# Layer 1 attention as one stream of items, with its finishing chain spread over later items

## What was changed

Layer 1 of the first three sequences becomes one stream of 144 items, one a step from step 57, without opening or draining between sequences. The links of a tile's finishing chain, in both layers, and the preparation of a finished sequence for the experts stand a whole item or more apart, by tables. The projections are cut into pieces by step and the fourth stands beside the last items. The layer 0 items are spread over 56 steps instead of 53, and mixing begins one step earlier behind ranking. The gates of the first three sequences come in single halves between items of the last. The finishing chain of the last tile and the preparation of the last sequence stand between expert chunks, and the rendezvous of three engines ahead of the experts is gone; ScalarE's loop over expert groups is unrolled. The gelu's input takes two VectorE operations instead of three, and for the first seven tiles the memory sums take products of 256 columns instead of 128, with a second addition.

```diff
-        sum_bank = bank[BANK_SUM][0:ROWS, 0:C]
+        sum_bank = bank[BANK_SUM][0:ROWS, :]
+        def sum_width(g):
+            return 2 if g <= TPB else 1
...
-        C_STEPS = range(-1, 52)
-        K_TILE1 = -2
         TICKS_TILE1 = range(18, 24)
+        C_STEPS = range(-1, 55)
+        QUICK = dict(copy=3, turn=3, divide=4, back=4, move=5, out=5, add=6, root=7, rooted=8)
+        EASY = dict(copy=3, turn=3, divide=5, back=6, move=8, out=8, add=10, root=12, rooted=13)
+        TICKS0 = ITEMS0 + EASY["rooted"]
+        def at0(n, stage):
+            return [i for i in range(1, NT) if n == H * i + H - 1 + (QUICK if i == 1 else EASY)[stage]]
...
-            j, n, total = k - C_STEPS.start, len(C_STEPS), TICKS0 - TICKS_TILE1.stop
+            j, n, total = k - C_STEPS.start, len(C_STEPS), TICKS0 + 1 - TICKS_TILE1.stop
...
-        def k_project(b):
-            return 8 * (TPB * b + TPB - 1) + 13
-        D_STEPS = 48
-        def ticks1(b, k):
-            j = k - k_project(b) - 2
-            return range(TICKS1 * j // D_STEPS, TICKS1 * (j + 1) // D_STEPS) if 0 <= j < D_STEPS else range(0)
...
+        MIX_AT, MIX_LAST = 3, 9
         def mix_steps(k):
-            return [(g, k - 8 * g - 4) for g in range(NT) if 0 <= k - 8 * g - 4 <= 9]
-        def project_steps(k):
-            return [(b, k - k_project(b)) for b in range(B) if 0 <= k - k_project(b) <= 2]
...
+            return [(g, k - 8 * g - MIX_AT) for g in range(NT) if 0 <= k - 8 * g - MIX_AT <= MIX_LAST]
+        def project_step(k, p):
+            return [b for b in range(B) if k - p == 8 * (TPB * (b + 1) - 1) + MIX_AT + MIX_LAST]
+        A1_AT = 57
+        ITEMS1, D_ITEMS = TILES * B, TILES * (B - 1)
+        K_END = A1_AT + D_ITEMS
+        EASY1 = dict(copy=3, turn=3, divide=4, back=5, move=6, out=6, add=7)
+        ALONE1 = dict(copy=3, turn=3, divide=5, back=5, move=7, out=6, add=8)
+        def at1(n, stage):
+            return [j for j in range(ITEMS1 // H)
+                    if n == H * j + H - 1 + (EASY1 if j < D_ITEMS // H - 1 else ALONE1)[stage]]
+        PREPARE = dict(stats=8, root=9, norm=10, turn=(11, 11), copy=(12, 12), logits=12, router=13, exp=14, top=15)
+        PREPARE2 = dict(stats=8, root=10, norm=11, turn=(15, 16), copy=(17, 18), logits=23, router=25, exp=27, top=28)
+        def preparing(n, stage, f=None):
+            b, m = divmod(n, TILES)
+            at = (PREPARE2 if b == B - 1 else PREPARE)[stage]
+            return [b - 1] if 0 < b and m == (at if f is None else at[f]) and n < ITEMS1 else []
...
+        GATES = {0: (0, 0, 0), 1: (0, 0, 1), 7: (0, 1, 0), 8: (0, 1, 1), 9: (1, 0, 0), 17: (1, 0, 1),
+                 24: (1, 1, 0), 25: (1, 1, 1), 31: (2, 0, 0), 32: (2, 0, 1), 33: (2, 1, 0), 39: (2, 1, 1)}
+        def gating(n):
+            return [GATES[n - D_ITEMS]] if n - D_ITEMS in GATES else []
+        CH = FCH
+        LAST = {"turn": 1, "divide": 6, "back": 5, "move": 9, "out": 8, "add": 13, "root": 15, "norm": 18,
+                "turn0": 17, "copy0": 22, "turn1": 21, "copy1": 26, "logits": 25, "router": 30, "exp": CH + 1,
+                "top": CH + 4, "gates0": CH + 5, "gated0": CH + 10, "gates1": CH + 10, "gated1": CH + 15,
+                "gates2": CH + 15, "gated2": CH + 20, "gates3": CH + 20, "gated3": CH + 25}
...
+                w = sum_width(g)
+                for r in range(0, RING, w):
+                    ins = pe.matmul(sum_bank[:, 0:C * w], ident[0:ROWS, 0:ROWS],
+                                    G[0:ROWS, c, r:r + w, C:2 * C] if w > 1 else G[0:ROWS, c, r, C:2 * C],
+                                    start=(c == 0 and r == 0), stop=(c == 3 and r + w == RING))
...
             for k in range(K_FIRST, K_END):
-                b1 = max(0, (k - 55) // TILES)
-                early = ticks0(k)
-                for j, n in enumerate(early):
-                    tick0(n)
+                early, n = ticks0(k), k - A1_AT
+                for j, m in enumerate(early):
+                    tick0(m)
                     if j == 0:
                         sums_piece(k)
-                late = ticks1(b1, k) if k >= 55 else range(0)
-                for j, n in enumerate(late):
-                    if n == 0:
-                        scores(1, NT + TPB * b1, 0)
-                    tick1(b1, n)
-                    if j == 0:
-                        sums_piece(k)
+                if n >= -1:
+                    if n == -1:
+                        scores(1, slot1(0), 0)
+                    else:
+                        tick1(n)
+                if not early:
+                    sums_piece(k)
+                project_piece(k)
+                if n >= 0:
                     tick1_end(n, BANK_Y)
-                    if b1:
-                        prepare(b1 - 1, n, BANK_Y)
-                if not early and not late:
-                    sums_piece(k)
-                for b, p in project_steps(k):
-                    if p == 0:
-                        turn(xn_1)
-                    if p == 1:
-                        project1()
+                    prepare(n, BANK_Y)
                 rank_piece(k)
...
-            b1 = B - 2
-            for k in range(K_END, k_project(B - 1) + 2):
-                for n in ticks1(b1, k):
-                    tick1(b1, n)
-                    tick1_end(n, BANK_Y)
-                for b, p in project_steps(k):
-                    if p == 1:
-                        project1()
-            pe.wait_ge(usum_free, 1)
-            take(BANK_Y)
-            for n in range(2):
-                scores(1, NT + TPB * (B - 1), n, True)
-            for n in range(TICKS1):
-                tick1(B - 1, n, True)
-                tick1_end(n, BANK_X)
-                prepare(B - 2, n, BANK_X)
-                for b in range(B - 1):
-                    for i in range(2):
-                        if n == 14 + 6 * b + 3 * i:
-                            if b == 0 and i == 0:
-                                pe.wait_ge(gates_ready, B - 1)
-                            gates(b, i, BANK_X)
-            turn(xn_3, BANK_X)
-            logits(B - 1)
-            pe.wait_ge(gates_ready, B)
-            for i in range(2):
-                gates(B - 1, i, BANK_X)
-            pe.drain().then_inc(arrived, 1)
-            pe.wait_ge(go_pe, 1)
-            pe.sem_inc(go_pe, -1)
+            for n in range(D_ITEMS, ITEMS1 + 2):
+                tick1(n)
+                if n < ITEMS1:
+                    tick1_end(n, BANK_X)
+                    prepare(n, BANK_X)
+                    for b, i, f in gating(n):
+                        gates(b, i, f, BANK_X)
+            def last_piece(at):
+                if at == LAST["turn"]:
+                    finish_turn(BANK_SUM)
+                if at == LAST["back"]:
+                    finish_back(BANK_SUM)
+                if at == LAST["out"]:
+                    finish_out(1, BANK_SUM)
+                for f in range(2):
+                    if at == LAST[f"turn{f}"]:
+                        turn_part(xn_3, f, BANK_SUM)
+                if at == LAST["logits"]:
+                    logits(B - 1, BANK_SUM)
+                for j in range(4):
+                    if at == LAST[f"gates{j}"]:
+                        gates(B - 1, j // 2, j % 2, BANK_SUM)
...
+                    last_piece(FCH * g + m)
...
+                if n >= 0:
+                    exp_all(n)
+                    project_piece(k)
+                    between_items(n, BANK_Y, BANK_Y)
+                    if n >= 2:
+                        move(1, n - 2)
+                if n >= -1:
+                    copy_scores(n + 1)
...
-            with act.Fori(0, GROUPS):
+            for n in range(D_ITEMS, ITEMS1 + 2):
+                if D_ITEMS < n <= ITEMS1:
+                    exp_rest(n - 1)
+                if n < ITEMS1:
+                    exp_all_alone(n)
+                    between_items(n, BANK_X, BANK_X)
+                    for b, i, f in gating(n - 2):
+                        gates(b, i, f, BANK_X)
+                move(1, n - 2)
+                if n + 1 < ITEMS1:
+                    copy_scores(n + 1)
+            finish_copy()
...
+            for g in range(GROUPS):
                 for m in range(FCH):
                     act.wait_ge(zg_ready, 1)
                     act.sem_inc(zg_ready, -1)
                     act.activation(zg[m % FF_RING], zg[m % FF_RING], ACT.Gelu,
                                    bias=col("b1", m)).then_inc(g_ready, 1)
+                    last_piece(FCH * g + m)
...
-                dve.tensor_tensor(gl[:, 0, :], x, x, ALU.mult).then_inc(pk_self, 1)
+                dve.scalar_tensor_tensor(gl[:, 1, :], x, GELU_B, x, ALU.mult, ALU.mult).then_inc(pk_self, 1)
                 yield
                 dve.wait_ge(pk_self, 1)
                 dve.sem_inc(pk_self, -1)
-                dve.tensor_scalar(gl[:, 1, :], gl[:, 0, :], GELU_B, 1.0, ALU.mult, ALU.add).then_inc(pk_self, 1)
-                yield
```

(195 more changed lines are left out.)

258 lines of the change are left out of this document (82 added, 176 removed).

## The program it belongs to

```python
h = L0_tok(x)                                   # 5-frame patches @ W, relu, batch norm
h = h + L0_attn(layernorm(h))                   # 8 heads, rope, causal mask with a third of the keys dropped
h = h + L0_ffn(layernorm(h))                    # memory layer, below
h = h + L1_attn(layernorm(h))                   # 8 heads, below
h = h + L1_ffn(layernorm(h))                    # 8 dense experts, gates from the two best, below

# L0_ffn: per token and head, the 8 best of 64 sums of the 8 best of two score rows of 128
x = einsum('nd,nhkd->nhk', q_tok, w_down_embed[indices])
vals = gelu(x) * softmax(best_s)
out = einsum('nhk,nhkd->nd', vals, w_up_embed[indices])

# L1_attn: x + depthwise convolution of 3, then q, k, v; softmax over the 16 largest scores of a row
_, idx = lax.top_k(einsum('bmd,bld->bml', q * scale, k), 16)

# L1_ffn
top_p, _ = lax.top_k(softmax(x @ Wg), 2); top_p /= sum(top_p)
for i in range(2):
    h = gelu(einsum('btd,edf->ebtf', x * top_p[..., i:i+1], W1) + b1)
    out += einsum('ebtf,efd->btd', h, W2) + b2_sum
```

## Where the time went without the edit

| | |
|---|---|
| median of 3 runs | 3179.3 us (3174.24 to 3180.58) |
| the profiled execution | 3174.37 us, span 3172.5 us |
| TensorE busy | 2352.6 us (74%) |
| VectorE busy | 2116.8 us (67%) |
| GpSimd busy | 1815.9 us (57%) |
| ScalarE busy | 1531.4 us (48%) |
| mean granted TensorE clock | 0.848 |

### Its profile

The page is one execution under the profiler, slowest core; times in us unless marked ns, Lnnn a source line. Parts: engine busy times, 40 slices in busy tenths (PEclk is TensorE's granted clock), DMA queues, the critical chain, the costliest instruction groups (busy, mean ns, idle before and its releaser), DMA issues. The chain is left out here.

```text
span 3172.5 us, 46035 instructions
## 1 busy us (share of the span) xinstructions
PE 2352.6 (74%) x12128; PEld 1615.1 (51%) x12128; DVE 2116.8 (67%) x8119; ACT 1531.4 (48%) x3271; POOL 1815.9 (57%) x1780
## 2 busy tenths in 40 slices
PE   5688788878567767757776676667767777769998
PEld 3455555656455555545554554455555444534443
DVE  3445646454588788859778885887885555647776
ACT  2335454545345434534454454435544445536665
POOL 0244647466666666677667667766664122227776
PEclk7789988989689788867888886788888788879999
DMA  3122323233223333333333333323332100000000
GB/s 64 39 72 67 92 64 99 64 94 91 85 84 95 92 90 91 93 103 94 91 87 100 90 92 101 99 83 94 94 93 66 57 1 2 1 1 4 4 7 7
DMA packets 91892, 217.86 MB, mean 69 GB/s; under 512 B 37665, under 2 KB 40892, under 8 KB 91398
## 3 DMA queue, kind: packets, MB, share of 16 engines
q0 software_dynamic: 73728, 201.42, 22.1%
q1 hardware_dynamic: 17503, 13.49, 1.7%
q10 hardware_dynamic: 422, 0.16, 0.0%
HBM read 210.35 MB, written 1.53 MB: 67 GB/s over the span
## 5 line engine op out<-in xcount | busy, mean ns | idle before, releaser
L1643 POOL DMA_INDIRECT arena<-in_tables,idx x1536 | 1498.4, 976 | 929.5 <-POOLq L1640 468.4
L444 PE MATMUL psum<-att,v_b 125*17 125x125 f32 x3392 | 524.0, 310 | 46.2 <-PEq L440 40.8
L429 PE MATMUL psum<-ident,att 125*125 125x125 f32 x1696 | 313.3, 319 | 315.0 <-PEq L423 312.0
L889 ACT ACTIVATE arena<-arena,vals 125x128 f32<-125x128 f32 x1536 | 464.9, 390 | 34.7 <-ACTq L885 30.0
L429 PEld LDWEIGHTS psum<-ident,att 125*125 125x125 f32 x1696 | 262.9, 220 | 415.5 <-issue 404.9
L444 PEld LDWEIGHTS psum<-att,v_b 125*17 125x17 f32 x3392 | 341.6, 110 | 161.7 <-issue 69.6
L552 PE MATMUL psum<-arena,ident 125*125 125x128 f32 x3072 | 379.5, 284 | 4.1 <-PEq L550 3.9
L552 PEld LDWEIGHTS psum<-arena,ident 125*125 125x125 f32 x3072 | 364.9, 197 | 27.7 <-issue 26.1
L414 PE MATMUL psum<-QK,q_slot 128*125 128x512 f32 x384 | 250.0, 738 | 146.3 <-PEq L412 146.3
L794 ACT ACTIVATE att<-att,negmax 125x746 f32<-125x746 f32 x144 | 131.8, 916 | 465.6 <-ACTq L793 465.3
L1339 DVE CUSTOM_DVE_ANT_0 arena<-arena,xn 125x128 f32<-125x128 f32 x1536 | 340.1, 286 | 7.8 <-DVEq L1077 4.9
(11 more groups left out here) (173 smaller groups left out, 3315.2 us busy)
## 6 DMA issues: line engine op xcount, KB each, us to landing
arena<-in_tables,idx POOLq DMA_INDIRECT x1536
q_slot<-QK SPq DMA_DIRECT2D x384, 7.8 KB
arena<-in_W SPq DMA_DIRECT2D x2, 2048.0 KB, 10.3
arena<-in_x SPq DMA_DIRECT2D x5, 186.5 KB
stage<-in_mask SPq DMA_DIRECT2D x1, 793.5 KB
pkwq<-in_pkwq SPq DMA_DIRECT2D x1, 512.0 KB, 13.9
pkkeys<-in_pkkeys SPq DMA_DIRECT2D x1, 512.0 KB, 14.2
out<-h_tok SPq DMA_DIRECT2D x2, 250.0 KB
```

The costliest lines, as they stand in the source:

```text
L429: ins = pe.transpose(dst, pr[n % 3][:, ROWS * c:ROWS * (c + 1)], ident[0:ROWS, 0:ROWS])
L444: ins = pe.matmul(bank[BANK_O][row:row + VW, column:column + ROWS], v_b[:, par, h, c, :], pt[n % 2][:, ROWS * c:ROWS * (c + 1)], start=(c ...
L889: ins = act.activation(up, up, ACT.Copy, scale=vals[:, k:k + 1])
L1643: pool.indirect_dma_start(out=G[:, c, r, :], out_offset=None, in_=t["tables"], in_offset=bass.IndirectOffsetOnAxis(ap=idx[p][:, k:k + 1], ...
```

## Forecast, written ahead of the run

Neither GpSimd nor VectorE was taken as full: the loss was in-order waiting, above a gather floor of 10 us a step. 3179 - 93 - 10 - 50 - 26 = 3000, stated as 3005 us, range 2935 to 3090.

## Measured

The kernel now needs 4.5% less time.

| | before | after |
|---|---|---|
| median | 3176.8 us (3173.75 to 3180.58) | 3035.1 us (3033.69 to 3037.19) |
| ratio, 95% interval | | 0.9554 (0.9537 to 0.9570) |
| span of the profiled execution | 3172.5 us | 3033.9 us |

The change made the kernel faster by 4.5%; the range of 2935 to 3090 held the time, and the forecast of 3005 was 30 us low.

What follows compares the result with a forecast made beforehand.

Steps and rivals of the forecast that it cites:

- The stream: Layer 1 of the first three sequences: 139 memory steps at 10.7 us, five light ones at 5; 1512 us, 93 less.
- The last sequence: From its first item to its last copy, 312.4 us: about half of 107 lost to finishing and gates returns, 50.
- The tail: Last copy to first expert product, 35.8 us of serial chain: goes under the expert stage, 10 return, 26 less.
- Layer 0: Ahead of the stream: spread chain and shorter gelu give perhaps 10 us; layer 0 items spread over two more steps.
- The other side: Steps stay at 11.6 us, later hand-overs wait, the tail moves into expert stalls: 3200 us; chance of slower 0.05.

## Looking back

### Why the prediction held, and where its terms were wrong

The kernel went from 3176.8 to 3035.1 us, a ratio of 0.9554 (0.9537 to 0.9570), where 3005 us in a range of 2935 to 3090 had been forecast. The main cause is in two stages. In the stream of layer 1's first three sequences, which became 87.5 us shorter, GpSimd nearly stopped waiting for the other engines to use the rows that it had gathered (13.4 us against 128.8 over 112 steps), and its indirect gathers came to stand back to back. In the last sequence VectorE no longer met its links of the finishing chain too early, which gave 49.4 of the 64.9 us there. A third gain of 34.6 us is the serial chain ahead of the experts, which went under their work.

**The stream: size right, reason partly wrong.** The forecast priced a step, which holds eight gathers, at 10.7 us, between a floor of 10 and the 11.6 of before, and the stream at 93 us less. It measured 10.65 us a step over the 112 steps between the rankings of tiles 9 and 23, and 87.5 us less. GpSimd's waits for free rows fell from 128.8 to 13.4 us over those steps. About 33 us of that went back into the gathers themselves, busy 917.6 us for 896 of them against 884.6 us for 900. The floor was therefore not the 10 us that a single pair of gathers had shown but about 10.5, the window's 1195 us less the 15 of waiting, over 112 steps. That the gathers bound the step after the change was shown by leaving out two of sixteen: the step fell to 10.09 us and the time to 2954.0 us. One gather fewer in a step is worth 1.33 us by their cadence and 0.56 came, so the next bound is near. The Trainium skill, "DMA: Bandwidth & Descriptors", section "SWDGE vs HWDGE vs iDMA", says that for DMAs issued from GpSimd the descriptors are computed in software on GpSimd's own cores. The trace agrees in that a gather holds the engine, for 0.95 us at the median and 1.02 on the mean of the 1.33 from one to the next (1195 us for 896).

The forecast gave three reasons for the waiting before: steps with two items, the sequences' openings, and the finishing chain. Steps with two items as such cost little: 17 of them, each followed by a step without an item, cost 8 us in all. The chain waited only together with an uneven pace. VectorE waited 79.0 us at its divisions and additions over these steps before; with all its links back in their old places, except at the tile that meets the projection and at the stream's last, but at one item a step, it waited 15.9 us there, and the stream took 1509.5 us against 1518.0. So spreading the chain was worth nothing here once the pace was even. With the links of VectorE in their old places and nine items in eight steps for 43 steps, then five steps without any, as before, it waited 56.6 us there, GpSimd waited 62.5 us for free rows, and the 112 steps took 1233.8 us instead of 1185.1. That is 49 of the 95 us by which the latter is under the 1280.2 of before; over the whole stream it is 36 of 96. The openings, put back in the same kernel, do not show: the stretches with the second and third took 80.2 and 83.1 us against 86.9 and 87.2. Whether this pace would cost as much with the spread chain is open.

The rest of the stream's gain, half to two thirds of it, is not settled. The gelu and the wider sums are ruled out (3021.1 us without them), and so is the phase between ranking and mixing (10.57 us a step). Of the 57.6 us between the stream's last item and the last sequence's first before, where the forecast saw the fourth projection, 10.3 were left after. But 42.1 were there with the old pace back and the projection still beside the last items, so moving it gave some 15 us; this is an estimate from the two gaps. The projections cut into pieces, and the order of ScalarE's copies and exponentials, were not tried by themselves.

**The last sequence: mechanism right, size too small.** Of the 107 us lost to the finishing chains and the experts' gates half was expected back, 50 us; 64.9 came. With the chain put back to its old places, and each gate half copied one item earlier as before, 49.4 of them were lost again: 296.9 us against 247.5. VectorE's ten waits at divisions and additions, 54.8 us before, vanished and came back with 53.2, so it was the chain that cost. One item between hand-overs is enough: with the chain drawn together but one item left to each of VectorE's links the stage kept 250.1 us. The other 15 us belong to the gates and the preparation, which is only argued.

**The tail: right.** The serial chain of 35.8 us between the last copy and the first expert product became 1.2, and 12.1 came back in the expert stage, 22.5 net where 26 was forecast. Within the expert stage ScalarE reloads its function table four times, 1.28 us each, for the root and the exponential.

**Layer 0: the step that failed.** The forecast took 10 us off for layer 0's spread chain and the shorter gelu, and put the two more steps ahead of the stream at nothing. The stage ahead of layer 1's first item became 36.3 us longer, a miss of 46 us and more than the whole error of the sum. The chain takes one PSUM bank three times a tile; spread out, it holds it for two items each time instead of one, and the eight products of a sequence's projection take the same bank in between. TensorE's waits ahead of those products rose from 13.9 to 36.6 us, and what stood behind them in its queue waited too. With layer 0's chain as short as before and all else kept, the kernel took 3012.5 us, these waits were 24.2 us, and of the 37.7 us by which the ranking of the memory layer's tile 8 had come later, 23.0 were back. The Trainium skill, "PSUM — Partial Sum Buffer", section "PSUM bank collisions raise a hardware error", has semaphores guard PSUM by bank and quadrant, not by address. The kernel guards by whole banks, and that is why a bank that is held but idle costs here. Of the remaining 15 us, undoing the shorter gelu and the wider sums gave back 3.8; the others are open. The projection's eight products had also been moved, from eight ticks in a row to eight spread over fifteen, and that was not tried by itself.

**The other side**, 3200 us, did not come: it had the steps stay at 11.6 us and the tail move into stalls of the expert stage.

### What to carry to other kernels

Where a chain goes back and forth between engines with in-order queues, leave one item of other work between its links; a second item bought nothing in the last sequence (250.1 us with one, 247.5 with the second), and where the links share a PSUM bank with other work it cost, as in layer 0. Where GpSimd's gathers bound a stretch, spread the other work evenly over it: a lead of one item was nearly absorbed, a lead built up over dozens of steps, with a chain of short distances in it, was not. Try such a chain again after the pace has changed, as its waits may have come from the pace. Before pricing such a bound take the cadence over a long window, where its slower pieces count, and not one pair.

### What the runs showed of the hardware

The mean indirect gather grew longer and the median did not. Over the 112 steps the mean was 983 ns before (884.62 us for 900) and 1024 ns after (917.60 us for 896); the medians over the whole kernels are 949 and 946 ns. That they stand closer together does not explain it: with two of sixteen left out GpSimd waited 37.2 of 400 us for free rows, 9%, and the mean was still 1020 ns (279.46 us for 274).

Most of it is in 16 gathers of those steps in the kernel after that took 2.06 to 2.65 us, together 26 us above the median. Before, the longest took 1635 ns, and with mixing a step later 1719. Each of the 18 long ones in the whole kernel after ran while VectorE did a pair of the ranking's operations on one-hot rows, as here:

```profile
1131.39 1.28 DVE L1315 TENSOR_TENSOR onehot<-onehot,i8f 125x512 f32<-125x512 f32 x2
1131.68 2.65 POOL L1642 DMA_INDIRECT arena<-in_tables,idx  x1 [0.30 <-issue]
```

Gathers also ran beside these operations in the kernel before and stayed under 1.64 us, so what makes the long ones is not shown.
